# Scanning four images at a time beside the depthwise stage of the four before

**Profile.** The page is one execution under the profiler, slowest core; times in us unless marked ns, Lnnn a source line. Parts: engine busy times, 40 slices in busy tenths (PEclk is TensorE's granted clock), DMA queues, the critical chain, the costliest instruction groups (busy, mean ns, idle before and its releaser), DMA issues. The chain is left out here.

```text
span 10428.5 us, 231394 instructions
## 1 busy us (share of the span) xinstructions
PE 8597.5 (82%) x94534; PEld 4317.5 (41%) x94534; DVE 8119.3 (78%) x8233; ACT 3960.2 (38%) x3404; POOL 392.1 (4%) x661
## 2 busy tenths in 40 slices
PE   8788858888888886888888888799996788888787
PEld 4453323333333332333333333366664344444443
DVE  7557759999999997999999999622223677777774
ACT  4310004444444443444444444322222455455452
POOL 0001110000000000000000000000000011111111
PEclk9889979999999998999999999999998899889998
DMA  9779987778888875444444444499996688888888
GB/s 325 239 213 352 349 240 204 224 214 225 232 223 212 233 209 199 153 153 152 151 151 153 152 154 151 138 242 241 241 242 169 154 207 209 205 205 206 204 212 182
DMA packets 1685247, 2170.22 MB, mean 208 GB/s; under 512 B 703444, under 2 KB 1326231, under 8 KB 1659415
## 3 DMA queue, kind: packets, MB, share of 16 engines
q1 hardware_dynamic: 1463574, 1617.72, 60.9%
q0 software_dynamic: 77568, 277.40, 7.6%
q10 hardware_dynamic: 143872, 272.68, 7.2%
HBM read 1473.85 MB, written 693.64 MB: 208 GB/s over the span
## 5 line engine op out<-in xcount | busy, mean ns | idle before, releaser
L699 PE MATMUL ve_ps<-ve_S,held_w_dir 128*128 128x512 f32 x2048 | 1145.2, 643 | 494.0 <-DVE ve_S L685 489.8
L1189 PE MATMUL dw_ps<-dw_tile,dw_diag 32*32 32x512 f32 x36864 | 1220.5, 598 | 44.7 <-DVE dw_tile L1136 21.7
L674 DVE TENSOR_TENSOR_SCAN ve_S<-ve_gate,ve_xn 128x1024 f32<-128x1024 f32 x512 | 1145.4, 2279 | 74.2 <-DMA ve_gate<-gates 46.5
L674 DVE TENSOR_TENSOR_SCAN ho_S<-ho_gate,ho_xn 128x1024 f32<-128x1024 f32 x512 | 1143.7, 2275 | 69.5 <-ACT ho_xn L919 46.6
L680 DVE TENSOR_TENSOR_SCAN ho_M<-ho_gate,ho_S 128x1024 f32<-128x1024 f32 x512 | 1145.3, 2279 | 0.7
L680 DVE TENSOR_TENSOR_SCAN ve_M<-ve_gate,ve_S 128x1024 f32<-128x1024 f32 x512 | 1145.3, 2279 | 0.0
L700 PE MATMUL ve_ps<-ve_M,held_w_neg 128*128 128x512 f32 x2048 | 1114.1, 627 | 0.0
L1452 PE MATMUL ga_ps<-ga_rows,ga_w_att 32*32 32x512 f32 x28672 | 1019.7, 615 | 74.2 <-DMA ga_rows<-maps 39.5
L699 PE MATMUL ho_ps<-ho_S,held_w_dir 128*128 128x512 f32 x2048 | 1050.0, 594 | 0.0
L700 PE MATMUL ho_ps<-ho_M,held_w_neg 128*128 128x512 f32 x2048 | 1048.0, 593 | 0.0
L1189 PEld LDWEIGHTS dw_ps<-dw_tile,dw_diag 32*32 32x32 f32 x36864 | 830.3, 103 | 434.0 <-issue 181.4
(11 more groups left out here) (174 smaller groups left out, 10179.3 us busy)
## 6 DMA issues: line engine op xcount, KB each, us to landing
ve_gate<-gates SPq DMA_DIRECT2D x518, 512.0 KB, 5.3
dw_tile<-x SPq DMA_DIRECT2D x480, 320.0 KB, 6.0
sp_xin<-x SPq DMA_DIRECT2D x128, 1024.0 KB
iv_xin<-x SPq DMA_DIRECT2D x128, 1024.0 KB, 15.5
x<-iv_xin POOLq DMA_DIRECT2D x128, 1024.0 KB, 9.4
ve_img<-x SPq DMA_DIRECT2D x64, 2048.0 KB
pb<-ve_img SPq DMA_DIRECT2D x64, 2048.0 KB
ho_x_in<-x SPq DMA_DIRECT2D x256, 512.0 KB, 5.2
```

The costliest lines, as they stand in the source:

```text
L674: dve.tensor_tensor_scan(flat(S[:, d, :], r), flat(gate[d], r), flat(xn, r), 0.0, ALU.mult, ALU.add).then_inc(step, 1)
L699: nc.tensor.matmul(out, w_pos[:, first + d, :], S[:, d, e], start=(d == 0 and extra is None), stop=False)
L1189: last = nc.tensor.matmul(ps[C * j:C * j + C, u, q, :].rearrange("p (r w) -> p r w", w=W), diag[C * q:C * q + C, tap, :], tile[C * q:C * q ...
```

**Timings so far.**

| | before |
|---|---|
| measured time, median of 3 | 10431.33 us |
| the profiled execution, its own time | 10430.13 us |
| span of its trace | 10428.5 us |
| busy: TensorE, VectorE, ScalarE, GpSimd | 8597.5, 8119.3, 3960.2, 392.1 us |
| moved by DMA | 2170.22 MB, 208 GB/s over the span |

**Task.**

```python
x = x + _L0_conv_ref(_gn(x), ...)   # spectral mixing of 32 x 32 modes
x = x + _L1_conv_ref(_gn(x), ...)   # four scans, 1x1 mix of the 128 results, relu
x = x + _L2_conv_ref(_gn(x), ...)   # 3x3 depthwise, its kernels computed from the image's means
x = x + _L3_conv_ref(_gn(x), ...)   # gate, 1x1 mix, 7x7 attention over channel max and mean

# one scan of layer 1, along rows or columns, in either direction
def step(prev, xs):
    xr, wr = xs
    new = jnp.maximum(wr * prev + xr, 0.0)
    return (new, new)
```

**Change tried.** A new stage takes the horizontal scans of four images and, from the second round on, the depthwise work of the four images scanned before; statistics and kernels are computed after each round for its four images, and the plain depthwise stage does only the last four. In the new stage a chunk is 8 rows per quarter, the four images alternate within a chunk of rows, and gates are reloaded for each such chunk. S and M have one buffer per direction and the depthwise rows one. Mixing is done by 32 x 32 matmuls in 16 tile positions, whose output is turned back by TensorE after ScalarE's relu; VectorE adds it from PSUM in between its scans. VectorE does both sum scans, both resets, then the minima. Statistics of depthwise results move from VectorE to ScalarE. Layer 2's result is stored in y itself, and the last stage adds to it by a store of GpSimd's queue that accumulates in DRAM, without fetching the residual. The diff is cut to its core; the old horizontal stage, which goes whole, is shown above.

```diff
                                        t["w_dir"], t["w_neg"], 2).then_inc(mixed, 1)
-def horizontal_phase(nc, top, NB, x1, pb, gates, t, norm, x2, mv):
+GI = 4
+RC = 8
+CE = RC * W
+NK = QR // RC
+STEPS = GI * NK
+RD = 8
...
+SLOTS = 2
+ND = QR // RD
+PITCH = 264
+COL = 4
+TAPS = 9
+EARLY = 2
...
+def scan_depthwise_phase(nc, top, tag, b0, x1, pb, gates, io, norm, x2, mv2, dw):
...
+        gt = sb("gate", [P, 2, 2, Q, 512])
+        x_in, xn = sb("x_in", [P, 4, Q, 512]), sb("xn", [P, 2, CE])
+        pb_in = sb("pb_in", [P, Q * Q, 2 * QR])
+        S, M = sb("S", [P, 2, CE]), sb("M", [P, 2, CE])
+        y, seen = sb("y", [P, Q, 512]), sb("seen", [P, CE])
...
+        ps = mem.enter_context(nc.psum_tensor(tag + "ps", [P, Q, 512], F32))
+        if dw is not None:
+            tile, out = sb("tile", [P, RD + 2, PITCH]), sb("out", [P, 2, Q, 512])
...
+        rows = lambda v, at, b, k, j: bass.AP(v.tensor, at + b * (C * HW) + (k * RC + 2 * j) * W, [[HW, C], [QR * W, Q], [1, 512]])
...
+                def load_gates(k):
+                    if k >= 2:
+                        sp.wait_ge(step, 8 * GI * (k - 1))
...
+                        for j in range(Q):
...
+                def load_x(n):
+                    if n >= 4:
+                        sp.wait_ge(x2_out[n % 4], 64 * (n // 4))
+                        sp.wait_ge(counted, n - 3)
+                    for j in range(Q):
+                        sp.dma_start(x_in[C * j:C * j + C, n % 4, :, :], rows(x1, 0, image(n), chunk(n), j)).then_inc(x_full[n % 4], 16)
+                def load_pb(n):
+                    if n >= 1:
+                        sp.wait_ge(fwd_mixed, n)
+                    for j in range(Q):
+                        sp.dma_start(pb_in[C * j:C * j + C, :, :],
+                                     bass.AP(pb.tensor, image(n) * (C * HW) + (chunk(n) * RC + 2 * j) * QR,
+                                             [[HW, C], [QR * QR, Q * Q], [1, 2 * QR]])).then_inc(pb_full, 16)
+                def load_rows(n):
+                    b, k = dw["b0"] + n // ND, n % ND
+                    if n >= 1:
+                        sp.wait_ge(conved, n)
+                    for q in range(Q):
+                        r0 = 1 if (q, k) == (0, 0) else 0
+                        r1 = RD + 1 if (q, k) == (Q - 1, ND - 1) else RD + 2
+                        src = bass.AP(x2.tensor, (b * C * HW) + W + (q * QR + k * RD + r0 - 1) * W, [[HW, C], [W, r1 - r0], [1, W]])
+                        sp.dma_start(tile[C * q:C * q + C, r0:r1, COL:COL + W], src).then_inc(d_full, 16)
...
+                for n in range(STEPS):
+                    if n + 2 < STEPS:
+                        load_x(n + 2)
+                    if n % GI == 0 and n // GI + 1 < NK:
+                        load_gates(n // GI + 1)
+                    if dw is not None and n + 1 < STEPS:
+                        load_rows(n + 1)
+                    if n + 1 < STEPS:
+                        load_pb(n + 1)
...
+            @block.gpsimd
+            def _(pool):
+                def store_x2(n):
+                    pool.wait_ge(added, n + 1)
+                    for j in range(Q):
+                        pool.dma_start(rows(x2, W, image(n), chunk(n), j), x_in[C * j:C * j + C, n % 4, :, :]).then_inc(x2_out[n % 4], 16)
+                def store_x3(n):
+                    pool.wait_ge(evac, n + 1)
+                    for j in range(Q):
+                        pool.dma_start(rows(dw["x3"], 0, dw["b0"] + n // ND, n % ND, j), out[C * j:C * j + C, n % 2, :, :]).then_inc(o_out[n % 2], 16)
+                for n in range(STEPS):
+                    if n >= 1:
+                        store_x2(n - 1)
+                    if dw is not None:
+                        store_x3(n)
...
+                def normalise(n):
+                    b = image(n)
...
+                    if n >= 2:
+                        act.wait_ge(step, 8 * (n - 1))
+                    act.activation(xn[:, n % 2, :], flat(x_in[:, n % 4, :, :]), ACT.Identity,
+                                   scale=norm[:, b, 0:1], bias=norm[:, b, 1:2]).then_inc(xn_ready, 1)
+                def rectify(n):
+                    act.wait_ge(bwd_mixed, n + 1)
+                    if n >= 1:
+                        act.wait_ge(back, n)
+                    act.activation(flat(y[:, :, :]), flat(ps[:, :, :]), ACT.Relu, bias=bias[:, 0:1]).then_inc(rectified, 1)
...
+                def count(n):
+                    i, k = n % GI, chunk(n)
+                    act.wait_ge(added, n + 1)
+                    if n >= 1:
+                        act.wait_ge(counted, n)
+                    act.activation(seen[:, :], flat(x_in[:, n % 4, :, :]), ACT.Identity, bias=neg[:, i:i + 1],
+                                   accum_out=sums[:, i, 0, k:k + 1]).then_inc(summed, 1)
+                    act.wait_ge(summed, n + 1)
+                    act.activation(seen[:, :], flat(x_in[:, n % 4, :, :]), ACT.Square, bias=neg[:, i:i + 1],
+                                   accum_out=sums[:, i, 1, k:k + 1]).then_inc(counted, 1)
...
+                def unload(n):
+                    e, k = n // ND, n % ND
+                    act.wait_ge(conved, n + 1)
+                    if n >= 2:
+                        act.wait_ge(o_out[n % 2], 64 * (n // 2))
+                    act.activation(flat(out[:, n % 2, :, :]), flat(ps_d[:, :, :]), ACT.Identity, bias=dw["shift"][:, e:e + 1],
+                                   accum_out=sums_d[:, e, 0, k:k + 1]).then_inc(evac, 1)
+                    act.wait_ge(evac, n + 1)
+                    act.activation(flat(ps_d[:, :, :]), flat(ps_d[:, :, :]), ACT.Square, bias=dw["shift_near"][:, e:e + 1],
+                                   accum_out=sums_d[:, e, 1, k:k + 1]).then_inc(d_counted, 1)
...
+                for n in range(STEPS):
+                    if n >= 1:
+                        rectify(n - 1)
+                    if 1 <= n and n + 1 < STEPS:
+                        normalise(n + 1)
+                    if dw is not None:
+                        unload(n)
+                    if n >= 1:
+                        count(n - 1)
+                rectify(STEPS - 1)
+                count(STEPS - 1)
...
+                def sums_of(n):
+                    g, xs = sequences(n)
+                    for d in range(2):
+                        if n >= 1:
+                            dve.wait_ge(bwd_mixed if d else fwd_mixed, n)
+                        dve.tensor_tensor_scan(order(S[:, d, :], d), order(g[d], d), order(xs, d), 0.0, ALU.mult, ALU.add).then_inc(step, 1)
+                    for d in range(2):
+                        dve.wait_ge(step, 8 * n + 1 + d)
+                        dve.memset(first(S[:, d, :], d), 0.0).then_inc(step, 1)
+                def minima_of(n, d):
+                    g, xs = sequences(n)
+                    dve.wait_ge(step, 8 * n + 3 + d)
+                    dve.tensor_tensor_scan(order(M[:, d, :], d), order(g[d], d), order(S[:, d, :], d), 0.0, ALU.mult, ALU.min).then_inc(step, 1)
+                def starts_of(n, d):
+                    g, xs = sequences(n)
+                    dve.wait_ge(step, 8 * n + 5 + d + d)
+                    dve.tensor_copy(first(S[:, d, :], d), first(xs, d)).then_inc(step, 1)
+                def add(n):
+                    dve.wait_ge(back, n + 1)
+                    xs = flat(x_in[:, n % 4, :, :])
+                    dve.tensor_tensor(xs, xs, flat(ps[:, :, :]), ALU.add).then_inc(added, 1)
...
+                def prepare(n):
+                    e, k = n // ND, n % ND
+                    if k not in (0, ND - 1):
+                        dve.sem_inc(prepared, 1)
+                        return
+                    if n >= 1:
+                        dve.wait_ge(conved, n)
...
+                for n in range(STEPS):
+                    if n % GI == 0:
+                        k = chunk(n)
+                        dve.wait_ge(gate_full[k % 2], 128 * (k // 2 + 1))
+                    dve.wait_ge(xn_ready, n + 1)
+                    sums_of(n)
+                    minima_of(n, 0)
+                    if n >= 1:
+                        add(n - 1)
+                    starts_of(n, 0)
+                    minima_of(n, 1)
+                    starts_of(n, 1)
+                    if dw is not None and n + 1 < STEPS:
+                        prepare(n + 1)
+                add(STEPS - 1)
...
+                def mix(w, src, start, stop):
+                    for g in range(Q):
+                        for j in range(Q):
+                            last = nc.tensor.matmul(ps[C * g:C * g + C, j, :], w[C * j:C * j + C, :], src[C * j:C * j + C, 512 * g:512 * g + 512],
+                                                    start=start, stop=stop, tile_position=(C * j, C * g))
+                    return last
+                def forward(n, start):
+                    wait_alone(pe, pb_full, 64 * n + 64, passed)
+                    if not start:
```

(121 more changed lines are left out.)

252 lines of the change are left out of this document (113 added, 139 removed).

**Estimate beforehand.** It took nearly full DMA engines and one row tile to bound combined chunks, TensorE's chain the last stage. 704 + 2190 + 240 + 337, about 3470 us for 4000, saves 530; the last stage saves 310: 9590 us, range 9300 to 9980.

**Effect.** Faster: a run takes 5.8% less time than it did.

The changed kernel takes 9823.86 us, the median of four runs (9813.78 to 9830.41), against 10429.38 us before: a ratio of 0.9416, 95% interval 0.940 to 0.9433, or 605.5 us less. The forecast was 9590 us, 840 us less.

What follows compares the result with a forecast made beforehand.

Steps and rivals of the forecast that it cites:

- The gain, from overlap and residual: Scans and last stage: 12 of 16 images' depthwise work goes under the scans, and the residual's fetch and addition go.
- The combined chunk, 22.8 us: Scans beside depthwise work: one chunk, with one row tile refilled only after its taps, takes 22.8 us; 96 take 2190.
- 343 us saved for 530: First scan to end of depthwise stage: about 3470 us in place of 4000, 530 saved.
- DMA shares of the old stages to 22 us: Combined chunk: old DMA shares give 20 us; with reloaded gates and shorter packets for the vertical result, about 22 us.
- 9.5 us of taps: Combined chunk: TensorE needs 9.5 us of taps and 6 to 7 us of mixing, so it fits.
- The scans alone, 22 us per chunk: First round, four images scanned without depthwise work: 32 chunks of 22 us, 704 us.
- Statistics and fills, 240 us: Around the scan rounds: four fills with statistics and kernel computation take 240 us.
- The last four images, 337 us: Plain depthwise stage after the rounds: the last four depthwise images take 337 us.
- The last stage, 310 us saved: Last stage: without the residual's fetch and addition, 2.4 us less on each of 128 steps, 310 us.
- the 17.9 us: Last stage before the change: a step takes 17.9 us, 78 in 1400, of which VectorE waits 4.3 for the residual.
- two buffers hide the adding store: Last stage: the adding store, priced by no row, is assumed to be hidden by its two buffers.
- TensorE's chain sets the step: Last stage: once the residual's fetch and 2.29 us addition go, TensorE's own chain limits the step.

**Why the prediction was right, and where it missed.**

**The gain, from overlap and residual: right.** The forecast said that depthwise work would hide under the scans and that the residual's way out of the last stage would pay. Both are shown by undoing them alone: with the depthwise stage put back behind the scans the kernel took 10,302.7 us, 479 more than the change; with the residual's fetch, its addition and a plain store put back it took 10,120.0 us, 296 more (471 and 274 by the traces). These two are the main cause of the measured 605 us. The rebuilt stages take some 145 to 170 us of it back: without overlap the scan rounds and their statistics take 2847 us where the old scan stage took 2730, the depthwise stage takes 1280 for 1265, and 13 us are lost ahead of them.

**The combined chunk, 22.8 us: mis-sized; it is 24.7 to 24.9** (the three rounds that scan four images beside the depthwise work of four others took 791, 797 and 792 us for 32 chunks each, from the first scan to the last). This is the step that missed: 190 us on 96 chunks, where the rebuilt stages as a whole fell short of the forecast by 187 (343 us saved for 530). That the other terms of that sum, below, nearly cancel is luck. The forecast summed DMA shares of the old stages to 22 us and added 0.8 us for the single row buffer, as if loads and taps were spread over the chunk. They alternate: the rows are requested only when the last taps end, are in flight 12.0 us in the mean (9.0 to 19.2; 19 where the 2 MB of gates stand ahead on the same queue), and TensorE then needs 12.9 us until the next request. In this kernel and in six others whose loads or taps were varied, with chunks of 23.0 to 25.0 us, TensorE's last wait before the taps is for the rows in every chunk from 5600 to 6400 us, and the next request follows its last tap within 0.1 us.

TensorE's part is longer than the 9.5 us of taps in the forecast, which were read from the depthwise stage at a granted clock of 1.00. The 32 matmuls that turn the mixed result stand among the taps, and behind each wait for the rows the first 64 taps run at a granted clock of about 0.50 (1.2 GHz), 53 ns each in the chunk whose taps begin at 5878 us, against 33 ns at 1.00: an estimate from these rates is 1.3 us of every chunk. No run changed the clock alone.

That it is not the DMA engines' capacity alone is shown by leaving out the loads of the vertical result: the engines fell from 1.03 to 0.82 busy and the chunk only to 23.7 us (9720.2 us in all). That it is not TensorE's time alone is shown by leaving out four of the nine taps: 4.1 us less of TensorE's part, 3.1 us more of flight, 9732.1 us. Both cuts together gave 9638.2 us, nearly their sum, with the chunk at 23.0 us still above the 20.4 us of a round that only scans. A second row buffer, which would open the loop, could not be judged: TensorE's program loop, twice as long for it, was fetched again and again, and the kernel took 10,086.2 us.

What sets the length of a flight is not isolated. Without gates ahead it is 9.0 to 9.8 us where GpSimd's store of the scan result started 4.7 to 4.9 us before the rows were requested, 11.0 to 13.3 us where it started 2.5 to 3.1 us before, and mostly 13 to 15.5 us with five taps, where it started 0.6 us before, but no run moved the store alone. The Trainium skill, page "DMA: Bandwidth & Descriptors", section "Issuing engines are not separate DMA queues", says that transfers started by different engines run on the same 16 DMA engines and interleave; the trace fits this, with a 14.06 us flight on SyncE's queue beside two stores of GpSimd's, the engines at 0.98, in the kernel with five taps and the vertical result loaded once per round.

**The scans alone, 22 us per chunk: 20.4**, so 51 us better in the first round: VectorE is busy 487 of 500 us there, and long scans cost 4.41 us for 2048 elements against two of 2.28.

**Statistics and fills, 240 us: about 300.** From the last scan of a round to the first of the next, or to the first eviction of the plain depthwise stage, pass 64.5, 76.5, 76.8 and 77.5 us, and 7 before the first scan. **The last four images, 337 us: 317** from that eviction to the end of the stage.

**The last stage, 310 us saved: 271.5 by the traces.** The step fell from 17.5 to 15.35 us, 2.15 and not 2.4 us; the 17.9 us from which the forecast started count the steps in a window, and over all 128 steps it is 17.5. That two buffers hide the adding store was assumed, and came out so: VectorE, which must wait for it before it writes the buffer again, has 12.7 us of idle time in all before that multiplication (109 steps). TensorE's chain sets the step, as forecast: of the chain of work that ended last from 7900 to 9600 us, 67% are TensorE's matmuls and 11% ScalarE's eviction of the attention. The forecast did not name one part of the gain. TensorE waits less for that eviction before it mixes (327 us before, 130 after), and the same 43,008 matmuls of the stage keep it busy for 1790 us at a granted clock of 0.94 in place of 1902 at 0.88; with the fetch put back it is 1893 us at 0.89.

**What to carry to other kernels.**

When two stages are merged, sum not only each engine's busy time but each ring of one buffer: from the request to the landing, then to the release, and again. With a single buffer the two add up to the period, a flight has to be taken from a moment with the other transfers that will be issued beside it, not from a mean share, and the consumer's part at the clock that it has after the wait. Undo one half at a time to see which half pays: here a rebuild that was itself slower carried two gains that were larger.

**What the runs showed of the hardware.**

TensorE's granted clock was low behind each wait of the combined rounds. With 3.7 to 14.0 us of idle time before them, the first taps ran at 0.50 to 0.56 in all 30 chunks from 5600 to 6400 us, though the mixing matmuls before the wait had run at 1.00 in the three chunks from 5867 to 5933 us; the taps behind the turning matmuls ran at 0.95 to 1.00.

A longer program loop can cost more than the wait it removes. With TensorE's loop written over two chunks (960 matmuls and as many weight loads in the trace) instead of one, the instruction queue moved 2.47 MB in 900 us where it had moved 0.11 MB in 798, TensorE's waits on issue went from 5 to 207 us in such a stretch, and the kernel took 10,086.2 us, 262 more. That the refetching is the whole of it was not isolated. The Trainium skill, page "Runtime: NRT & Kernel Launch", section "Instruction fetch mechanics", says that TensorE's instruction memory has room for 2,048 instructions. The trace agrees as far as it goes: the loop over one chunk, with 960 instructions in the trace, shows hardly any such traffic; the 1,920 of the longer one lie just under that figure, with its waits, which that count leaves out, on top.

The adding store took 6.7 us of all 16 DMA engines per MB (0.450 of 1700 us for 114.18 MB on GpSimd's queue) where the plain one before had taken 3.0 (0.176 of 1400 us for 82.76 MB), and landed in 6.5 against 4.8 us; VectorE's 12.7 us of idle time in 109 steps are all that it can have cost by its buffers.

Packets half as many for the same bytes (1 KB for 512 B, for the vertical result alone) lowered the load queue's share only from 0.684 to 0.638 in the round that only scans, and the kernel by 22 us, at the edge of the noise; loads over 128 partitions in place of 32 (of x and the vertical result) lowered it to 0.446 there, and from 0.77 to 0.62 in the combined round, and the kernel by 49 us. So the span of partitions counted for more than the packet in the queue's share, though neither set the time by itself.
